# Gate rows spread over the partitions by DMA from DRAM instead of by matmul

### What does this kernel compute?

```python
# kind f0 (two of the eight layers): 15 experts of 1 x 128 hidden, the best 3 for each token, and one shared expert
probs = softmax(xt @ router_W + router_b)
top_p, top_i = top_k(probs, 3)
cw = zeros((n, 15)).at[arange(n)[:, None], top_i].set(top_p)
h = relu(einsum('nd,edh->neh', xt, eW1) + eb1)
ye = einsum('neh,ehd->ned', h, eW2) + eb2
x = x + relu(xt @ sW1 + sb1) @ sW2 + sb2 + einsum('ned,ne->nd', ye, cw)

# kind f1 (two layers): 8 experts of 4 x 128 hidden, the best 2 * n (expert, token) scores of all, and one shared expert
scores = softmax(xf @ gate_weight.T).T
vals, idx = top_k(scores.reshape(-1), 2 * n)
gate = zeros((8, n)).at[idx // n, idx % n].add(vals)
h = gelu(einsum('sd,edf->esf', xf, W1) + b1[:, None, :])
y = einsum('esf,efd->esd', h, W2) + b2[:, None, :]
x = x + einsum('es,esd->sd', gate, y) + gelu(xf @ Ws1 + bs1) @ Ws2 + bs2
```

### Which lines change?

`route` no longer cuts the gates into bf16 pieces: it transposes them in f32, keeps them in SBUF (`GT`, 16 rows) and stores them to a DRAM tensor `gates`. In `experts` SyncE loads one row of 512 gates to all 128 partitions for each gated expert and block, into a ring of 5 (f0) or 4 (f1) SBUF buffers, and VectorE multiplies by that buffer. The spreading matmul and its PSUM banks are gone. The shared expert, whose gate is 1, gets a copy on VectorE in place of the multiply. The three bf16 matmuls of the second bias become one in f32.

```diff
-    "f0": dict(gated=15, experts=16, chunks=1, act=ACT.Relu, top=3, ring=8, lag=4),
-    "f1": dict(gated=8, experts=9, chunks=4, act=ACT.Gelu_apprx_tanh, chosen=2 * B * S, ring=6, lag=4),
+    "f0": dict(gated=15, experts=16, chunks=1, act=ACT.Relu, top=3, ring=8, lag=4, gate_ring=5),
+    "f1": dict(gated=8, experts=9, chunks=4, act=ACT.Gelu_apprx_tanh, chosen=2 * B * S, ring=6, lag=4, gate_ring=4),
...
 # route, SyncE
             sp.wait_ge(staged, 32)
+            sp.wait_ge(gt_ready, NB)
+            sp.dma_start(w["gates"][0:ne, :], R["GT"][0:ne, :]).then_inc(g_stored, 16)
+            sp.wait_ge(g_stored, 16)
...
 # route, TensorE and ScalarE
-                    mm = pe.transpose(psG[n % 2][:, t * P // 2:(t + 1) * P // 2].bitcast(BF16), pieces[:, n * TB + t, :], C["ident16"][:, :])
+                    mm = pe.transpose(psG[n % 2][0:GW, t * P:(t + 1) * P], gate[:, n * TB + t, :], C["ident"][:, :])
...
-                nc.scalar.activation(R["GT"][:, n * BW:(n + 1) * BW], psG[n % 2][:, 0:BW // 2].bitcast(BF16), ACT.Copy).then_inc(gt_ready, 1)
+                nc.scalar.activation(R["GT"][:, n * BW:(n + 1) * BW], psG[n % 2][0:GW, :], ACT.Copy).then_inc(gt_ready, 1)
...
 # route, VectorE
-            cut = lambda c: pieces[:, :, GW * c:GW * (c + 1)]
-            chain.link(nc.vector.tensor_copy(cut(0), gate[:, :, :]))
-            chain.link(nc.vector.tensor_tensor(rest[:, 0], gate[:, :, :], cut(0), ALU.subtract))
-            chain.link(nc.vector.tensor_copy(cut(1), rest[:, 0]))
-            nc.vector.tensor_tensor(cut(2), rest[:, 0], cut(1), ALU.subtract).then_inc(pieces_ready, 1)
-
-            b2p, b2f = R["b2p"], w["b2r"]
-            chain.link(nc.vector.tensor_copy(b2p[:, 0, :], b2f[:, :]))
-            chain.link(nc.vector.tensor_tensor(b2f[:, :], b2f[:, :], b2p[:, 0, :], ALU.subtract))
-            chain.link(nc.vector.tensor_copy(b2p[:, 1, :], b2f[:, :]))
-            chain.step(nc.vector.tensor_tensor(b2p[:, 2, :], b2f[:, :], b2p[:, 1, :], ALU.subtract))
-            chain.step(nc.vector.tensor_copy(R["spread"][:, :, :], w["pick"][:, :].unsqueeze(2).broadcast_to([P, GW, P])))
...
 # experts
+        NG, RG = F["gated"], F["gate_ring"]
+        spread = sb("spread", [P, RG, BW])
+        spread_loaded = [sem(f"spread{s}") for s in range(RG)]
...
+        @block.sync
+        def _(sp):
+
+            def spread_gate(n, e):
+                row = w["gates"][e:e + 1, ds(n * BW, BW)].rearrange("e n -> (e n)")
+                sp.dma_start(spread[:, e % RG, :], row.partition_broadcast(P)).then_inc(spread_loaded[e % RG], 16)
+
+            def refill(n, e):
+
+                sp.wait_ge(hs_ready, RA + NP * n + chunks * (e + 1))
+                spread_gate(n + (e + RG) // NG, (e + RG) % NG)
+
+            for e in range(RG):
+                spread_gate(0, e)
+            with sp.Fori(0, NB - 1) as n:
+                for e in range(NG):
+                    refill(n, e)
+            for e in range(NG - RG):
+                refill(NB - 1, e)
...
 # experts, TensorE
-                    for b in range(3):
-                        pe.matmul(psY[p][:, :], R["b2p"][:, b, :], R["GT"][:, ds(n * BW, BW)], start=b == 0, stop=False)
+                    pe.matmul(psY[p][:, :], w["b2s"][0:NE, :], R["GT"][0:NE, ds(n * BW, BW)], start=True, stop=False)
...
-                if c == 0:
-
-                    if not (first(n) and e < 2):
-                        pe.wait_ge(hs_ready, RA + NP * n + chunks * (e - 1))
-                    pe.matmul(psG[(NE * p + e) % 2][:, :], R["spread"][:, e, :], R["GT"][:, here], start=True, stop=True).then_inc(g_full, 1)
...
 # experts, VectorE
-                dve.wait_ge(g_full, NE * n + e + 1)
-                nc.vector.tensor_tensor(hs[:, k % RA, :], h[:, k % RA, :], psG[(NE * p + e) % 2][:, :], ALU.mult).then_inc(hs_ready, 1)
+                if e < NG:
+                    dve.wait_ge(spread_loaded[e % RG], NG // RG * 16 * n + 16 * (e // RG + 1))
+                    nc.vector.tensor_tensor(hs[:, k % RA, :], h[:, k % RA, :], spread[:, e % RG, :], ALU.mult).then_inc(hs_ready, 1)
+                else:
+                    nc.vector.tensor_copy(hs[:, k % RA, :], h[:, k % RA, :]).then_inc(hs_ready, 1)
```

More of the change, by code:

```diff
@@ L1158, in route @@
         logits, ex = sb("logits", [P, NT, LW]), sb("ex", [P, NT, ne])
-        gate, pieces = sb("gate", [P, NT, GW]), sb("pieces", [P, NT, P], BF16)
+        gate = sb("gate", [P, NT, GW])
         most, total, inv = sb("most", [P, NT]), sb("total", [P, NT]), sb("inv", [P, NT])
@@ L1172, in route @@
         psN = bank("psN")
-        rest = sb("rest", [P, 2, NT, GW])
         w_ready, var_ready, sd_ready = sem("w_ready"), sem("var_ready"), sem("sd_ready")
@@ L1178, in route @@
         lg_in_psum, lg_ready = sem("lg_in_psum"), sem("lg_ready")
-        b2_ready = sem("b2_ready")
         dif_ready, ex_ready, preset = sem("dif_ready"), sem("ex_ready"), sem("preset")
         counted, summed = sem("counted"), sem("summed")
-        pieces_ready, gt_in_psum, gt_ready = sem("pieces_ready"), sem("gt_in_psum"), sem("gt_ready")
+        gate_ready, gt_in_psum, gt_ready, g_stored = sem("gate_ready"), sem("gt_in_psum"), sem("gt_ready"), sem("g_stored")
         same_ready, ranked = sem("same_ready"), sem("ranked")
@@ L1195, in _ @@
             sp.wait_ge(staged, 32)
+            sp.wait_ge(gt_ready, NB)
+            sp.dma_start(w["gates"][0:ne, :], R["GT"][0:ne, :]).then_inc(g_stored, 16)
+            sp.wait_ge(g_stored, 16)
         @block.gpsimd
         def _(pool):
-            nc.gpsimd.memset(pieces[:, :, :].bitcast(I32), 0)
-            nc.gpsimd.memset(w["b2r"][:, :], 0.0)
             nc.gpsimd.memset(gate[:, :, :], 0.0).then_inc(preset, 1)
@@ L1209, in _ @@
             ins.then_inc(preset, 1)
-            pool.wait_ge(preset, 2)
-            for c in range(3):
-                pool.dma_start(w["b2r"][GW * c:GW * c + F["experts"], :], w["b2"]).then_inc(b2_ready, 16)
             def rest_of_weights(k, name):
@@ L1259, in _ @@
                 pe.matmul(psR[1][:, 0:NCOL], ones[:, :], same[:, :], start=True, stop=True).then_inc(ranked, 1)
-            pe.wait_ge(pieces_ready, 1)
+            pe.wait_ge(gate_ready, 1)
             for n in range(NB):
@@ L1289, in _ @@
             dve.wait_ge(preset, 2)
-            dve.wait_ge(b2_ready, 48)
             def normalise(n, p, i):
@@ L1339, in _ @@
                 chain.link(nc.vector.tensor_tensor(ex[:, :, :], ex[:, :, :], wide(inv[:, :], ne), ALU.mult))
-                chain.link(nc.vector.scalar_tensor_tensor(gate[:, :, 0:ne], marked[:, :, 0:ne], -NEG, ex[:, :, :], ALU.is_ge, ALU.mult))
+                nc.vector.scalar_tensor_tensor(gate[:, :, 0:ne], marked[:, :, 0:ne], -NEG, ex[:, :, :], ALU.is_ge, ALU.mult).then_inc(gate_ready, 1)
             else:
@@ L1386, in _ @@
                 chain.link(nc.vector.tensor_tensor(pick[:, :], pick[:, :], over[:, :], ALU.add))
-                chain.link(nc.vector.tensor_tensor(gate[:, :, 0:ne], pick[:, :].rearrange("p (e t) -> p t e", e=ne),
-                                                   score[:, :, :].rearrange("p e t -> p t e"), ALU.mult))
-            cut = lambda c: pieces[:, :, GW * c:GW * (c + 1)]
-            chain.link(nc.vector.tensor_copy(cut(0), gate[:, :, :]))
-            chain.link(nc.vector.tensor_tensor(rest[:, 0], gate[:, :, :], cut(0), ALU.subtract))
-            chain.link(nc.vector.tensor_copy(cut(1), rest[:, 0]))
-            nc.vector.tensor_tensor(cut(2), rest[:, 0], cut(1), ALU.subtract).then_inc(pieces_ready, 1)
-            b2p, b2f = R["b2p"], w["b2r"]
-            chain.link(nc.vector.tensor_copy(b2p[:, 0, :], b2f[:, :]))
-            chain.link(nc.vector.tensor_tensor(b2f[:, :], b2f[:, :], b2p[:, 0, :], ALU.subtract))
-            chain.link(nc.vector.tensor_copy(b2p[:, 1, :], b2f[:, :]))
-            chain.step(nc.vector.tensor_tensor(b2p[:, 2, :], b2f[:, :], b2p[:, 1, :], ALU.subtract))
-            chain.step(nc.vector.tensor_copy(R["spread"][:, :, :], w["pick"][:, :].unsqueeze(2).broadcast_to([P, GW, P])))
+                nc.vector.tensor_tensor(gate[:, :, 0:ne], pick[:, :].rearrange("p (e t) -> p t e", e=ne),
+                                        score[:, :, :].rearrange("p e t -> p t e"), ALU.mult).then_inc(gate_ready, 1)
 def experts(nc, nm, F, C, X, R, w):
@@ L1414, in experts @@
         bank = lambda name: ctx.enter_context(nc.psum_tensor(nm + name, [P, BW], F32))
-        psH, psG, psY, psT = [bank("psH0"), bank("psH1")], [bank("psS0"), bank("psS1")], [bank("psY0"), bank("psY1")], bank("psX")
+        psH, psY, psT = [bank("psH0"), bank("psH1")], [bank("psY0"), bank("psY1")], bank("psX")
+        NG, RG = F["gated"], F["gate_ring"]
+        spread = sb("spread", [P, RG, BW])
+        spread_loaded = [sem(f"spread{s}") for s in range(RG)]
         h, hs, yS = sb("h", [P, RA, BW]), sb("hs", [P, RA, BW]), sb("yS", [P, 2, BW])
         high, low = sb("high", [P, RH, BW], F32R), sb("low", [P, RH, BW], F32R)
```

(22 more changed lines are left out.)

### What did one profiled run look like?

How to read it: one execution, slowest core, us unless ns; L and a number is a source line. 1 busy time by engine, 2 the same in 40 slices (tenths; PEclk the granted TensorE clock), 3 DMA queues, 4 the chain that set the end, 5 groups by cost and what they waited for, 6 DMA issues and landing times. The chain is left out here.

```text
span 4789.4 us, 83561 instructions
## 1 busy us (share of the span) xinstructions
PE 3911.9 (82%) x21483; PEld 2031.4 (42%) x21805; DVE 3065.6 (64%) x6268; ACT 2801.4 (58%) x5170; POOL 1653.5 (35%) x1496
## 2 busy tenths in 40 slices
PE   3999977966996796699993399976999999837998
PEld 2333335732223573234432277752223232326776
DVE  5877775444556546477777644456878787875444
ACT  3566644755885475266662088851667676606887
POOL 2111114752222575111111188871000000025887
PEclk8999987988998798699996599986999999958999
DMA  3111110014231001211220000002111110010000
GB/s 94 29 22 29 24 30 1 0 40 88 53 53 44 1 0 42 41 29 22 29 29 21 20 1 0 1 21 65 22 15 15 22 15 16 14 40 1 1 0 18
DMA packets 87903, 120.97 MB, mean 25 GB/s; under 512 B 20686, under 2 KB 53876, under 8 KB 86036
## 3 DMA queue, kind: packets, MB, share of 16 engines
q1 hardware_dynamic: 87128, 116.24, 12.2%
q0 software_dynamic: 384, 0.08, 0.0%
HBM read 86.08 MB, written 32.30 MB: 25 GB/s over the span
## 5 line engine op out<-in xcount | busy, mean ns | idle before, releaser
L1562 POOL TENSOR_TENSOR f_low<-f_hs,f_high 128x512 fp32r<-128x512 f32 x832 | 1074.1, 1293 | 398.6 <-ACT f_high L1513 361.2
L871 ACT ACTIVATE b_prob<-b_st 128x512 f32<-128x512 f32 (+3 forms) x1408 | 821.9, 659 | 390.2 <-PE b_st L820 274.0
L890 DVE TENSOR_REDUCE a_halfmax<-a_row 128x1 f32<-128x512 f32 (+2 forms) x1676 | 844.0, 552 | 313.5 <-PE a_row L753 187.4
L1548 DVE TENSOR_TENSOR f_hs<-f_h,f_psS 128x512 f32<-128x512 f32 x832 | 572.6, 688 | 715.6 <-ACT f_h L1519 714.5
L871 ACT ACTIVATE a_prob<-a_st 128x512 f32<-128x512 f32 (+3 forms) x1536 | 640.2, 494 | 413.7 <-PE a_st L820 318.9
L890 DVE TENSOR_REDUCE b_halfmax<-b_row 128x1 f32<-128x512 f32 x1106 | 695.2, 685 | 179.4 <-PE b_row L750 146.7
L1519 ACT ACTIVATE f_h<-f_psH,f_b 128x512 f32<-128x512 f32 x832 | 573.7, 690 | 269.9 <-PE f_psH L78 264.4
L750 PE MATMUL a_row<-a_K,a_Q 96*128 96x512 bf16 (+2 forms) x1676 | 528.1, 350 | 98.6 <-issue 70.7
L820 PE MATMUL b_st<-b_Q,b_K 128*128 128x512 bf16 (+3 forms) x1672 | 497.8, 360 | 52.6 <-ACT b_prob L871 25.4
L1513 ACT ACTIVATE f_high<-f_hs 128x512 fp32r<-128x512 f32 x832 | 517.8, 622 | 0.9 <-DVE f_hs L1548 0.9
L733 POOL TENSOR_SCALAR_AFFINE_SELECT a_prob<-a_prob 128x512 f32<-128x512 f32 x256 | 163.1, 637 | 997.0 <-ACT a_prob L871 997.0
(11 more groups left out here) (340 smaller groups left out, 4802.8 us busy)
## 6 DMA issues: line engine op xcount, KB each, us to landing
a_Q<-scratch_q SPq DMA_DIRECT2D x216, 64.0 KB
a_K<-scratch_k SPq DMA_DIRECT2D x216, 64.0 KB
b_Q<-scratch_q SPq DMA_DIRECT2D x216, 64.0 KB
b_K<-scratch_k SPq DMA_DIRECT2D x216, 64.0 KB
f_stage<-in_f_W SPq DMA_DIRECT2D x4, 2304.0 KB, 9.0
scratch_q<-a_piecesq SPq DMA_DIRECT2D x16, 384.0 KB, 2.8
scratch_k<-a_piecesk SPq DMA_DIRECT2D x16, 384.0 KB, 3.3
scratch_q<-b_piecesq SPq DMA_DIRECT2D x16, 384.0 KB, 2.9
```

Of the source, the lines that this page charges most:

```text
L871: nc.scalar.activation(prob[:, s % RING_P, AT_ONCE * part:AT_ONCE * (part + 1), q0:BW], st[x % ST][:, :, q0:BW], ACT.Exp, scale=scale).the ...
L890: return nc.vector.tensor_reduce(halfmax[:, ring % 2, j, qt, half:half + 1], slot[:, 0:width], AX_X, ALU.max)
L1548: nc.vector.tensor_tensor(hs[:, k % RA, :], h[:, k % RA, :], psG[(NE * p + e) % 2][:, :], ALU.mult).then_inc(hs_ready, 1)
L1562: nc.gpsimd.tensor_tensor(low[:, k % RH, :], hs[:, k % RA, :], high[:, k % RH, :].bitcast(F32), ALU.subtract).then_inc(low_ready, 1)
```

### How long did it take before?

| | |
|---|---|
| time, median of 3 | 4791.04 us (4789.86 to 4792.22) |
| profiled execution, its own time | 4791.38 us |
| its span | 4789.4 us |
| PE busy | 3911.9 us (82%) |
| PE weight load busy | 2031.4 us (42%) |
| DVE (VectorE) busy | 3065.6 us (64%) |
| ACT (ScalarE) busy | 2801.4 us (58%) |
| POOL (GpSimd) busy | 1653.5 us (35%) |
| mean granted TensorE clock | 0.891 of full speed |

### Did it help?

The kernel now needs 2.6% more time.

The changed kernel takes 4915.2 us (median of 4 runs, 4912.92 to 4920.25) beside 4790.45 us before (4 runs, 4787.3 to 4792.22): ratio 1.0263, 95% interval 1.0245 to 1.028. It is 125 us slower; 343 us had been forecast.

A forecast was written before the change was run, and what follows sets the result against it. TensorE bound the expert stages before; afterwards VectorE and GpSimd taking turns would. To 4791 us it added +302 for the pairs, +20 for gate store and first loads, +20 for clock risk: 5133 us, range 5040 to 5320.

The forecast's parts named there:

- 1.64 and 1.49 us a pair: Expert stages before the change: time per (expert, chunk) pair in top-3 and top-k stages, 1278 us over 256 and 576 pairs.
- That the engines exclude each other: Expert stages: VectorE's multiply with both operands in SBUF and GpSimd's subtraction were expected to exclude each other.
- The price of a pair: Expert stages: 1.29 plus 0.55 to 0.69, about 1.92 us per gated pair; with the shared expert 1580 us, or +302.
- The shared expert's copy: Expert stages: the copy is shorter than the multiply, giving some 1.7 us a pair for 80 pairs.
- The saving on TensorE, 92 us: Expert stages: spreading matmuls taken off TensorE, 256 x 0.23 + 144 x 0.23 = 92 us, less the f32 bias matmul's cost.
- The forecast's other case: Expert stages: multiply doesn't wait for GpSimd, TensorE sets the pair, 4729 us; faster by over 0.2% had chance 0.05.
- The gate store and first loads: Ahead of four expert stages: +20 us, less the piece cutting replaced; the broadcasts themselves run ahead and hide.
- The clock, +20 us for a risk: Expert stages: TensorE idles about 0.5 us per pair and its clock may fall; 20 us added for the chance.

### Why the prediction had the direction and the mechanism right and the size wrong

The change slowed the kernel by 125 us because VectorE's multiply got both its operands from SBUF, and such an instruction and GpSimd's subtraction run one after the other instead of side by side. Before, the gate row came from PSUM; the multiply took 688 ns and the subtraction 1294 ns at the same time, and TensorE, at 1.48 us for a pair in the top-k (f1) layers and busy 298 of 300 us there, set the pace. Afterwards the two take turns, 1.70 us for a gated pair. Two runs show it from both sides. The kernel before with nothing changed but the multiply's operand, a constant SBUF tile in place of the PSUM bank, took 4921.7 us beside 4787.8, 134 us more and so all of the loss. The changed kernel with h in two PSUM banks, the DMA broadcasts kept, took 4723.9 us, 1.4% less than the kernel before; its multiply was back at 692 ns and its subtraction at 1295.

- **Which stage pays.** The top-3 (f0) layers were at 214 us each, 1.68 us for a pair, almost where the exclusion puts them, and stayed at 215 (+2.6 us for both). The f1 layers went from 424.1 and 425.8 us to 482.4 and 484.2 (+116.7 us). The forecast had used 1.64 and 1.49 us a pair, 1278 us in sum; the four stages of before measure 1277. The 1.64 is a little low, as three of the 122 ScalarE instructions that it counts are copies of a block's sum; the 1.49 is a little high.
- **That the engines exclude each other: right.** It was read from two instructions of the route in the kernel before: a VectorE operation of 256 elements that lasted 9.88 us beside a GpSimd subtraction of 9.88 us and ended 0.29 us after it. By the Trainium skill (SBUF — State Buffer, "SBUF: two separate sides") a VectorE instruction with two SBUF inputs and a GpSimd instruction that reads SBUF lock each other out, whichever starts first; the traces agree, 1742 and 1710 ns in place of 688 and 1294. The addition to X, which VectorE does in the same stage with one operand in PSUM, took 678 ns and was not held up.
- **The price of a pair: the step that failed.** The forecast took 1.29 us for the subtraction plus 0.55 to 0.69 for the multiply, 1.92 us a pair, 1580 us for the four stages. Measured were 1.70 us and 1396 us, +119 in place of +302; the 0.22 us too much on 752 gated pairs make 165 of the 218 us by which the forecast was high. The subtraction's 1.29 us was the part of it that was mis-sized. The recorded durations are not what the engines deny each other. With the multiply done twice the kernel took 5371.6 us, so an added multiply costs the pair 456 / 752 = 0.61 us and not 0.69. What is left of the 1.70 us for the subtraction is 1.09 us, not 1.29. The trace of before had both numbers. GpSimd's subtraction in the route took 4522 ns for 2048 elements and 9912 ns for 4608 (the least and the most in the first row), or (9912 - 4522) / 2560 = 2.105 ns an element, which makes 1.08 us for 512 and leaves 0.21 us that is start and end. And VectorE's operations with two SBUF operands of 512 elements start 0.60 us apart when nothing holds them up (the other rows):

```profile
L1217 POOL TENSOR_TENSOR f_W1l<-f_stage,f_W1h x4: 4522/7214/9912, 709.9 to 4219.0; 128x2048 fp32r<-128x2048 f32 x2, 128x4608 fp32r<-128x4608 f32 x2
...
49.81 0.68 DVE L440 TENSOR_TENSOR a_piecesq<-a_restq,a_piecesq 128x512 bf16<-128x512 f32 x1
50.41 0.68 DVE L440 TENSOR_TENSOR a_piecesk<-a_restk,a_piecesk 128x512 bf16<-128x512 f32 x1
```

1.08 + 0.60 = 1.68 us. That the pair splits into just these two parts is worked out and not measured by a run of its own; that it takes 1.70 us is measured. The same page of the Trainium skill has the lock held for the whole instruction; if that were the recorded duration, a pair would take 1.98 us, and the measured 1.70 us decides.
- **The shared expert's copy: somewhat too high.** It had been put at 1.7 us a pair. The f1 stage's 482.4 us less 256 gated pairs of 1.70 leave 47 us for the other 31, 1.5 us each.
- **The saving on TensorE, 92 us: wiped out, as forecast.** The kernel before with only the operand moved, and so with all its matmuls, took 4921.7 us, the changed one 4915.2. Even with the exclusion taken away, by h in PSUM, the expert stages gained 59.3 us and not 92, that is 0.15 us for each spreading matmul taken away in the f0 and 0.14 in the f1 stages where 0.23 had been put. That run also has two h buffers in place of four and an f32 bias matmul, and what each of them takes wasn't tried. The forecast's other case, a multiply that doesn't wait, was put at 4729 us, near this run's 4723.9, but partly by luck: it took off 92 us and added 30, where in the profiled execution the stages gained 59.3, the routes lost 12.1 and the attention layers took some 14 us less.
- **The gate store and first loads, +20 us: too high.** The four routes grew by 10.9 us. The broadcasts hide, as forecast: with the reloads left out the kernel took 4910.9 us, within the noise of the changed one, and multiply and subtraction stayed at 1738 and 1707 ns.
- **The clock, +20 us for a risk: did not come.** The granted clock was 1.00 in both kinds of expert stage, and 0.99 with the multiply done twice, where TensorE was busy 238 of 300 us.
- **Not explained.** The last attention layer took 1000.6 us in the changed kernel and 1010.3 before. The same 1000 to 1002 us stand in all four other runs, the one with only the operand changed among them, so the change's DMA doesn't cause it. The granted clock over the last 700 of these 1000 us was 0.96 before, 0.98 in the changed kernel and 0.97 in the four others, so the longer time went with the lower clock; what lowered it stays open.

### What carries over to other kernels?

Before a VectorE operand is moved from PSUM to SBUF, look at what GpSimd does at that time: if it runs SBUF operations there, the two will take turns, and a matmul saved buys nothing. One operand left in PSUM is enough to avoid it, as the run with h in PSUM shows (4723.9 us against 4915.2). Two operations that exclude each other cost less than the sum of their recorded durations, here 1.70 us and not 0.69 + 1.29 = 1.98. What came close was, for GpSimd, the part that grows with the elements, taken from two sizes of the same operation (1.08 us), and, for VectorE, the distance from one operation to the next when nothing holds them up (0.60 us). The part that grows with the elements alone would be 0.53 us for VectorE, and 1.61 us in sum, which is too low. This is one pair of operations of one size.

### What the hardware did that had not been expected

- By the sums above, of a GpSimd subtraction recorded at 1.29 us some 0.2 us, and of a VectorE multiply recorded at 0.69 us some 0.08 us, add nothing to a pair, though the two exclude each other.
- A blocked instruction shows as a long one and its engine as busy. VectorE waited for other work only 5.8 us in 300 while its multiplies grew by 1.05 us each; no view of idle time names GpSimd as the cause. Only the duration of one form, compared with its shortest (680 ns at least, 1780 in the median), shows it:

```profile
L1549 DVE TENSOR_TENSOR f_hs<-f_h,f_spread x752: 680/1780/1792, 780.2 to 4892.1; 128x512 f32<-128x512 f32 x188
```

- Broadcasts into SBUF, 145 GB/s and a DMA share of 0.52 in the f0 stage, didn't lengthen an operation of VectorE or GpSimd: 1714 and 1725 ns with them, 1721 and 1724 with the reloads left out. With h in PSUM, beside 164 GB/s and a share of 0.84, they took 692 and 1291 ns.
